# VectorE's own sums of rows over l held back and made in groups behind TensorE's rounds of sums, in a recommendation tower on one core

## The chip, the core and the metric

The kernel runs on one core of a Trainium2 chip. The metric is the device time of one execution in microseconds, the median of the runs shown. A profiled execution gives the trace; times in it count from the start of its span.

## What is computed

```python
e = stack([tbl_f[ids[:, f]] for f in range(32)], axis=1)   # 512 x 32 x 64
z[b, p] = sum_kl e[b, i_p, k] * w[p, k, l] * e[b, j_p, l]  # 496 pairs i < j
h = concatenate([z, dense_ctx], axis=1)                    # 512 x 512
h = maximum(h @ W_top1 + b_top1, 0.0)
h = maximum(h @ W_top2 + b_top2, 0.0)                      # 512 x 256
y = h @ W_top3                                             # 512 x 1
```

Everything is float32. Nearly all of the work is the 496 bilinear forms of 64 x 64.

## The kernel before

The batch of 512 is done in two halves of 256. Embeddings are gathered by GpSimd's indirect DMAs (L435), four for each pair of fields m and half, and TensorE transposes them (L639) so that ScalarE can put them into `e_pairs` with k in the partitions (L477; every second pair also into `e_moved`, L483). This is the step `fields`; 32 of them, numbered 0 to 31 here over both halves.

The bilinear forms are done in 128 works, each of which fills two PSUM slots of seven, a slot being 128 x 512. There are two kinds.

- An **item** (64 in all) puts w in as the matmul's weights, so that l is in the partitions (L625). VectorE multiplies each of its slots with the fields j into `products` (L549), a ring of 12, and TensorE itself sums over l by a matmul with a selector into `z_ps` (L704). That sum is made in rounds of 8 entries (an item has 2 entries), 16 rounds in all; round n sums entries 8n to 8n+7, that is items 4n to 4n+3, and waits for the product of the last of them. A round is placed when one further item has been placed beyond those that it sums. Between the last of its items and the round stand also the duos that fell in between.
- A **duo** (64 in all) puts the fields in as weights, so that the batch is in the partitions (L676). VectorE multiplies each of its slots with the gathered fields into `rows` (L565), a ring of 12 units (a duo has two units; duo 8,9 holds units 8 and 9). Then each unit is reduced over l, outside PSUM, by one of three engines: ScalarE (L491: eight passes with an accumulator, 73 units), GpSimd (L450 to L454: halvings, 14 units, only after its gathers), or VectorE (L572: one tensor_reduce, 41 units). The step is ("reduce", u).

`schedule()` (L147) writes the whole order down beforehand, as a list STEPS that all engines walk, each taking its own steps in that order. It keeps planned clocks (`now`) and chooses the reducer of each unit from the backlog that the plan sees (`reduce_next`, L194). In the kernel before, a unit's reduction stands in the list two works behind its duo, whoever makes it. `sums` (L182) appends a round, and the copy of `z_ps` behind the last round of a half.

TensorE fills slots in the order of the list and waits for a slot to be free, that is for the product seven slots back (L605). VectorE waits, ahead of a product, for its slot to be filled, for the ring of products (L547) or of rows (L563: unit u - 12 reduced), and then goes on to whatever stands next in the list. `rows_z` (L708) waits for all reductions of a half, the first layer follows (L728, L734), the second (L743) and the last (L751). For the first half these steps are spread between the works of the second; for the second half they stand at the end, with rounds 14 and 15 among them.

The order before around rounds 7 to 10 and 12, as `schedule()` gives it. I is an item, D a duo by its units, r a reduction by unit and by engine (a ScalarE, d VectorE, p GpSimd), F a `fields` step, S a round:

```
... D52,53 I31 r50a r51d F19 F20 D54,55 r52d r53a I32 S7 copy_z_0 F21 F22 D56,57 r54d r55a I33
D58,59 r56a r57d D60,61 I34 r58a r59a D62,63 r60a r61d I35 F23 I36 clear_z_1 S8 r62d r63a F24
D64,65 D66,67 I37 r64a r65a D68,69 r66d r67a I38 D70,71 r68a r69d rows_z_0 I39 I40 S9 r70a r71d
F25 F26 I41 D72,73 D74,75 dense_1_0_0 I42 r72a r73a D76,77 r74d r75a D78,79 I43 r76a r77d
F27 F28 I44 S10 r78d r79a dense_1_0_1 D80,81 ...
... I49 r90d r91p D92,93 D94,95 I50 r92a r93a D96,97 r94p r95a dense_2_0_0 D98,99 I51 r96a r97p
D100,101 r98d r99a D102,103 I52 S12 r100p r101a dense_2_0_1 D104,105 ...
```

Of the kernel before, what the change touches and what calls it, by code (L numbers as in the profile page):

```python
# [23 lines left out]
ROW_RING = 12  # L24
# [23 lines left out]
DENSE_EVERY = 5  # L48
# [32 lines left out]
ENTRIES = 2 * len(ITEMS)  # L81
UNITS = 2 * len(DUOS)
# [64 lines left out]
def schedule():  # L147

    steps, who = [], []
    now = {"pe": 0.0, "dve": 0.0, "act": 0.0, "pool": GATHERS_END}
    freed, made, unit_made = [0.0] * SLOTS, [], []
    taken = items = duos = summed = cleared = placed = 0
    turn = 0.0
    dense = [("rows_z", 0)] + [("dense_1", 0, n) for n in range(N1 // P)]  # L160
    dense += [("dense_2", 0, n) for n in range(N2 // P)] + [("dense_3", 0)]

    def run(engine, ready, time):
        now[engine] = max(now[engine], ready) + time
        return now[engine]

    def landed(x):
        return FIRST_LANDED + LANDED_EVERY * x

    def moved_free():  # L170

        x = taken - 4
        return x < 0 or x % 2 == 0 or items > len(ITEMS) * (x // MS) + ITEMS.index(("left", x % MS))

    def take_fields():
        nonlocal taken
        steps.append(("fields", taken // MS, taken % MS))
        done = run("pe", max(landed(taken), freed[-SLOTS]), TRANSPOSES)
        freed.append(run("act", done, EVACUATE * (1 + taken % 2)))
        taken += 1  # L180

    def sums(count):  # L182
        nonlocal summed, cleared
        h = summed // ENTRIES
        if cleared == h:
            steps.append(("clear_z", h))
            cleared += 1
        steps.append(("sum", summed, count))
        run("pe", made[summed + count - 1], SWITCH + SUM * count)
        summed += count  # L190
        if summed == ENTRIES * (h + 1):
            steps.append(("copy_z", h))

    def reduce_next():  # L194
        u = len(who)
        ready = unit_made[u]
        engine = "dve"
        if u < 2 * UNITS - 2:
            for other in ("act", "pool"):
                if now[other] <= ready + BACKLOG[other]:  # L200
                    engine = other
                    break
        run(engine, ready, REDUCE[engine])
        who.append(engine)
        steps.append(("reduce", u))

    def work(step, times):
        done = run("pe", freed[1 - SLOTS], BLOCKS)
        steps.append(step)
        for _ in range(2):  # L210
            times.append(run("dve", done, PRODUCT))
            freed.append(times[-1])

    due = [0]
    while items < 2 * len(ITEMS) or duos < 2 * len(DUOS):
        if taken < HALVES * MS and now["pe"] >= landed(taken) and moved_free():
            take_fields()
            continue
        can_item = items < 2 * len(ITEMS) and taken > MS * (items // 32) + ITEMS[items % 32][1]
        can_duo = duos < 2 * len(DUOS) and taken > MS * (duos // 32) + 2 * DUOS[duos % 32][0] + 1  # L220
        if can_item and can_duo:
            left_items, left_duos = 2 * len(ITEMS) - items, 2 * len(DUOS) - duos
            turn += left_duos / (left_duos + max(left_items - LAST_ITEMS, 0))
            take_duo = turn >= 1
            turn -= take_duo
        elif can_item or can_duo:
            take_duo = can_duo
        else:
            take_fields()
            continue  # L230
        if take_duo:
            work(("duo", *divmod(duos, 32)), unit_made)
            duos += 1
        else:
            work(("item", *divmod(items, 32)), made)
            items += 1
        placed += 1
        while 2 * items - SUM_LAG - summed >= SUM_BATCH:
            sums(SUM_BATCH)
        due.append(2 * duos)  # L240
        while len(who) < due[max(0, placed - REDUCE_LAG)]:
            reduce_next()
        if dense and len(who) >= UNITS + 4 and summed >= ENTRIES and placed % DENSE_EVERY == 0:
            steps.append(dense.pop(0))
            run("pe", 0.0, 4 * BLOCKS / 2)
    while len(who) < 2 * duos:
        reduce_next()
    steps += dense
    steps += [("rows_z", 1)] + [("dense_1_rows", 1, n) for n in range(N1 // P)]
    while summed < 2 * items:  # L250
        sums(min(SUM_BATCH, 2 * items - summed))
    steps += [("dense_1", 1, n) for n in range(N1 // P)]
    steps += [("dense_2", 1, n) for n in range(N2 // P)] + [("dense_3", 1)]
    return steps, who


def dlrm_tower(nc, dense_ctx, ids, tables, W_top1, b_top1, W_top2, b_top2, W_top3, w, out):
    STEPS, REDUCERS = schedule()
    W1_RUNS, EMPTY = runs_of_w1()
    item_at = places_of_items()  # L260
# [514 lines left out]
```

How the kernel before makes its waits and increments, by code:

```python
        def wait_filled(engine, s, odd=None):  # L385
            engine.wait_ge(slot_filled, filled_at[s if odd is None else (s, odd)] + 1)
# [1 line left out]
        def wait_product(engine, s, odd):  # L389
            engine.wait_ge(products_ready, made_at[s, odd] + 1)
# [10 lines left out]
        @block.sync  # L401
# [3 lines left out]
                for i in range(FIELDS - 2):  # L405
                    j = max(RANGES[r], 2 * (i // 2 + 1))
                    k = RANGES[r + 1] - j
                    if k > 0:
                        sp.dma_start(weights[64 * (i % 2):64 * (i % 2) + 64, place(i, j):place(i, j) + k, :],
                                     w[pair(i, j):pair(i, j) + k, :, :].rearrange("p k l -> k p l")
                                     ).then_inc(weights_loaded[r], 16)
            sp.dma_start(w2_sb[:], W_top2.rearrange("(t p) n -> p t n", p=P)).then_inc(w1_loaded, 16)
            for row, k, bank, at, c in W1_RUNS:
                sp.dma_start(w1_sb[at:at + k, bank, c, :], W_top1[row:row + k, :]).then_inc(w1_loaded, 16)
            sp.wait_ge(y_ready, 2)
            sp.dma_start(out.rearrange("n o -> o n"), y_sb[:]).then_inc(y_stored, 16)
            sp.wait_ge(y_stored, 16)
# [1 line left out]
        @block.gpsimd  # L419
        def _(pool):
            pool.wait_ge(constants_ready, 3)
            pool.affine_select(out=identity[:], in_=identity[:], compare_op=ALU.not_equal, fill=1.0,
                               base=0, pattern=[[-1, P]], channel_multiplier=1).then_inc(identity_ready, 1)
            pool.wait_ge(ids_loaded, 16)
```

## Time and profile before

| | us |
|---|---|
| three runs, median | 251.03 |
| lowest and highest | 249.53, 251.05 |
| the profiled execution's own time | 250.69 |
| its span in the trace | 248.9 |
| granted TensorE clock over the span | 0.986 of full |

Rows of a timeline give start, duration, engine, line, operation, output and inputs, count of instructions merged, and in brackets the idle time before with what ended it. Instructions merged in one row overlap, so a row of four products of some 0.68 us lasts less than four times that. TensorE's float32 matmuls show as two instructions each: a work is 8, a round is 16. In rows of stretches the figures behind the stretch are its length, then busy time and count of each engine, the granted clock as a share of full speed, the DMA share and GB/s.

### The profile page before, as it was taken

The page shows a single profiled execution, that of the slowest core. Times are in us where ns is not written, and L with a number is a line of the kernel's source. Part 1 is how long each engine was busy: PE and PEld are TensorE (multiplying, and loading weights), DVE is VectorE, ACT ScalarE, POOL GpSimd, SP SyncE. Part 2 cuts the span into 40 slices and gives each one's busy share as a digit, 9 for nine tenths or more (in the row PEclk, how much of TensorE's full clock was granted, in tenths as well). Part 3 has the DMA queues.
Part 4 walks back from the last instruction along what each step waited for, and adds up shares of the span by engine and source line. Part 5 has one row for each costly group of instructions (what it writes and reads, how often), then busy time and mean ns, then how long its engine had stood idle before and what let it go on. Part 6 is the DMA issues. An engine that isn't in the chain of part 4 may idle for free.

```text
span 248.9 us, 5448 instructions
## 1 busy us (share of the span) xinstructions
PE 211.9 (85%) x1496; PEld 141.9 (57%) x1496; DVE 183.8 (74%) x323; ACT 165.7 (67%) x1232; POOL 151.8 (61%) x217
## 2 busy tenths in 40 slices
PE   0118798699999989899998969999899999969886
PEld 0004454476575857557573836658586666834663
DVE  4004246499999999999999796859959699996410
ACT  0030111185989999899999691989939999991021
POOL 4777777777777777777777777713727634740000
PEclk9999999889999999999999999999999999997999
DMA  4999989983213211111111111100000000000000
GB/s 77 181 178 209 205 184 200 211 189 67 54 38 94 50 33 26 26 30 26 28 29 26 29 29 26 29 12 0 3 1 3 3 1 3 0 1 3 0 0 0
DMA packets 40922, 14.35 MB, mean 58 GB/s; under 512 B 37820, under 2 KB 38332, under 8 KB 40893
## 3 DMA queue, kind: packets, MB, share of 16 engines
q1 hardware_dynamic: 33916, 9.51, 20.8%
q0 software_dynamic: 4096, 4.20, 8.8%
q10 hardware_dynamic: 2880, 0.30, 1.1%
q8 instruction: 12, 0.20, 0.3%
q14 instruction: 18, 0.14, 0.2%
HBM read 14.00 MB, written 0.00 MB: 56 GB/s over the span
## 4 chain that ended last, share of the span: by engine, by line
PE 30%; DVE 29%; issue 21%; POOL 12%; ACT 4%; DMA 3%; DVEq 0%; ACTq 0%
DVE rows L565 14%; POOL gathered L435 12%; DVE products L549 10%; PE z_ps L704 7%; PE slots L676 7%; PE slots L625 6%; DVE row_sums L572 4%; PE slots L728 3%; PE slots L734 3%; ACT rows L491 2%; PE slots L743 2%; DMA gathered<-in_tbl,ids_sb 2%; DMA ids_sb<-in_ids 1%; PE slots L639 1%; PE slots L751 1%
## 5 line engine op out<-in xcount | busy, mean ns | idle before, releaser
L491 ACT ACTIVATE rows<-rows 128x64 f32<-128x64 f32 x584 | 139.7, 242 | 11.8 <-DVE rows L565 11.7
L435 POOL DMA_INDIRECT gathered<-in_tbl,ids_sb x128 | 121.0, 945 | 40.1 <-issue 36.6
L549 DVE TENSOR_TENSOR products<-slots,e_pairs 128x512 f32<-128x512 f32 x128 | 81.2, 680 | 39.9 <-PE slots L625 33.5
L491 ACT ACTIVATION_READ_ACCUMULATOR rows<-rows 128x1 f32 x584 | 110.0, 188 | 0.0
L565 DVE TENSOR_TENSOR rows<-slots,gathered 128x512 f32<-128x512 f32 x128 | 80.8, 680 | 9.0 <-PE slots L676 8.2
L625 PE MATMUL slots<-e_pairs,weights 64*128 64x256 f32 x448 | 75.8, 415 | 1.6 <-ACT e_moved L483 0.9
L676 PE MATMUL slots<-weights,e_pairs 64*128 64x256 f32 x512 | 73.7, 393 | 2.9 <-DVE rows L565 1.6
L676 PEld LDWEIGHTS slots<-weights,e_pairs 64*128 64x128 f32 x512 | 52.7, 189 | 16.4 <-issue 7.5
L625 PEld LDWEIGHTS slots<-e_pairs,weights 64*128 64x128 f32 x448 | 49.5, 197 | 17.4 <-issue 8.0
L450 POOL TENSOR_TENSOR rows<-rows 128x256 f32<-128x256 f32 (+4 forms) x70 | 27.7, 396 | 28.5 <-DVE rows L565 24.1
L704 PE MATMUL z_ps<-products,selector 128*32 128x512 f32 x256 | 31.7, 613 | 7.7 <-DVE products L549 7.6
L639 PE MATMUL slots<-identity,gathered 128*128 128x128 f32 x64 | 15.1, 319 | 21.2 <-DMA gathered<-in_tbl,ids_sb 20.8
L477 ACT ACTIVATE e_pairs<-slots 128x256 f32<-128x256 f32 x32 | 12.0, 374 | 29.7 <-PE slots L639 29.5
L639 PEld LDWEIGHTS slots<-identity,gathered 128*128 128x128 f32 x64 | 7.4, 146 | 35.5 <-issue 16.6
L572 DVE TENSOR_REDUCE row_sums<-rows 128x8 f32<-128x512 f32 x41 | 27.3, 674 | 0.0
L704 PEld LDWEIGHTS z_ps<-products,selector 128*32 128x32 f32 x256 | 6.8, 110 | 22.6 <-issue 11.2
L625 PE MATMUL slots<-e_pairs,single_weights 64*128 64x256 f32 x32 | 11.5, 443 | 0.0
L625 PE MATMUL slots<-e_moved,single_weights 64*128 64x256 f32 x32 | 10.9, 424 | 0.0
L477 ACT ACT_TABLE_LOAD x1 | 1.3, 1283 | 14.3 <-issue 14.3
L728 PE MATMUL slots<-z_sb,w_sb 128*128 128x256 f32 x32 | 8.2, 395 | 0.8 <-ACT z_sb L505 0.8
L734 PE MATMUL slots<-z_sb,w_sb 128*128 128x256 f32 x32 | 7.8, 382 | 0.7 <-ACT z_sb L499 0.7
L510 ACT ACTIVATE h_sb<-slots,b_sb 128x256 f32<-128x256 f32 x6 | 2.8, 467 | 8.4 <-PE slots L734 8.4
(35 smaller groups left out, 64.7 us busy)
## 6 DMA issues: line engine op xcount, KB each, us to landing
weights<-in_L_rec_w SPq DMA_DIRECT2D x48, 128.0 KB
gathered<-in_tbl,ids_sb POOLq DMA_INDIRECT x128, 2.5
weights<-in_L_rec_w SPq DMA_DIRECT2D x10, 64.0 KB
weights<-in_L_rec_w SPq DMA_DIRECT2D x6, 96.0 KB
w_sb<-in_W_top SPq DMA_DIRECT2D x1, 512.0 KB
w_sb<-in_W_top SPq DMA_DIRECT2D x32, 2.0 KB
w_sb<-in_W_top SPq DMA_DIRECT2D x24, 4.0 KB
weights<-in_L_rec_w SPq DMA_DIRECT2D x10, 32.0 KB
```

The lines of the kernel that those rows point to most:

```text
L435: pool.indirect_dma_start(out=gathered[:, x % GATHER_RING, t, f, :], out_offset=None, in_=tables[2 * m + f], in_offset=bass.IndirectOffset ...
L450: nc.gpsimd.tensor_tensor(of[:, :, 0:k], of[:, :, 0:k], of[:, :, k:2 * k], ALU.add).then_inc(rows_halved, 1)
L491: last = nc.scalar.activation(of, of, ACT.Copy, accum_out=row_sums_of(u)[:, t, k:k + 1])
L549: nc.vector.tensor_tensor(products[:, e % PRODUCT_RING, :].rearrange("p (c b) -> p c b", c=2), slot(s, odd).rearrange("p (c b) -> p c b", ...
L565: nc.vector.tensor_tensor(rows[:, u % ROW_RING, :, :, :].rearrange("p t (s f) k -> p t s (f k)", s=2), slot(s, odd).rearrange("p (t s k) - ...
L572: nc.vector.tensor_reduce(row_sums_of(u), rows[:, u % ROW_RING, :, :, :], mybir.AxisListType.X, ALU.add).then_inc(rows_reduced["dve"], 1)
L625: return nc.tensor.matmul(slot(s, odd)[:, HALF * c:HALF * c + HALF], weights_of.rearrange("k p l -> k (p l)"), fields, start=True, stop=True)
L639: last = nc.tensor.transpose(slot(s)[:, P * t:P * t + P], gathered[:, x % GATHER_RING, t, :, :].rearrange("p f k -> p (f k)"), identity[:])
L676: last = nc.tensor.matmul(slot(s, odd)[:, HALF * t:HALF * t + HALF], e_pairs[half:half + 64, a, HALF * h + P * t:HALF * h + P * t + P], we ...
L704: last = nc.tensor.matmul(z_ps[32 * q:32 * q + 32, :], selector[:, 31 - r:63 - r], products[:, e % PRODUCT_RING, :], start=False, stop=Tru ...
L728: nc.tensor.matmul(slot(s)[:, 0:HALF], w1_sb[:, 1, c, P * n:P * n + P], z_sb[:, 1, HALF * c:HALF * c + HALF], start=c == 0, stop=False, sk ...
L734: last = nc.tensor.matmul(slot(s)[:, 0:HALF], w1_sb[:, 0, c, P * n:P * n + P], z_sb[:, 0, HALF * c:HALF * c + HALF], start=False, stop=c == 1,
```

## The change

Reductions that fall to VectorE are no longer put into the list at once but kept in `held`. They are let out, oldest first, behind each round of sums; ahead of a duo that needs their place in the ring of rows; when the last duo of a half has been placed and its reductions are chosen; and at the end. The choice of engine for each unit, and the place of all other steps, stay as they are. The condition for placing a step of the first half's layers counts the units chosen less those held.

```diff
-    steps, who = [], []
+    steps, who, held = [], [], []
...
         steps.append(("sum", summed, count))
         run("pe", made[summed + count - 1], SWITCH + SUM * count)
         summed += count
+        release(len(who))
...
         who.append(engine)
-        steps.append(("reduce", u))
+        if engine == "dve":
+            held.append(u)
+        else:
+            steps.append(("reduce", u))
+
+    def release(before):
+
+        while held and held[0] < before:
+            steps.append(("reduce", held.pop(0)))
...
         if take_duo:
+
+            release(2 * duos + 4 - ROW_RING)
             work(("duo", *divmod(duos, 32)), unit_made)
...
         while len(who) < due[max(0, placed - REDUCE_LAG)]:
             reduce_next()
-        if dense and len(who) >= UNITS + 4 and summed >= ENTRIES and placed % DENSE_EVERY == 0:
+        if 2 * duos in (UNITS, 2 * UNITS):
+            release(len(who))
+        if dense and len(who) - len(held) >= UNITS + 4 and summed >= ENTRIES and placed % DENSE_EVERY == 0:
...
     while len(who) < 2 * duos:
         reduce_next()
+    release(len(who))
```

## Rows read from the trace of the kernel before

**Rows 1.** The page, part 1: busy time, share of the span, count

```profile
PE 211.9 (85%) x1496; PEld 141.9 (57%) x1496; DVE 183.8 (74%) x323; ACT 165.7 (67%) x1232; POOL 151.8 (61%) x217
```

**Rows 2.** Stretches of 20 us: length, then PE, PEld, DVE, ACT, POOL, clock, DMA

```profile
60.00:80.00 20.00, 19.93 (x150) 13.16 (x146) 20.00 (x34) 17.53 (x139) 15.13 (x17) 1.00 0.28 62
...
180.00:200.00 20.00, 19.52 (x142) 14.83 (x144) 14.36 (x25) 15.32 (x115) 10.94 (x31) 1.00 0.01 2
200.00:220.00 20.00, 18.98 (x151) 13.68 (x150) 20.00 (x34) 19.71 (x160) 10.86 (x30) 1.00 0.01 2
```

**Rows 3.** Groups by line and shape: VectorE's own sums of a unit

```profile
L572 DVE TENSOR_REDUCE row_sums<-rows 128x8 f32<-128x512 f32 x41 | 27.3, 674 | 0.0
```

**Rows 4.** Timeline of VectorE, the rows behind a gap, and one run of four products

```profile
95.81 1.29 DVE L565 TENSOR_TENSOR rows<-slots,gathered 128x512 f32<-128x512 f32 x2 [0.56 <-PE slots L676]
...
124.73 1.29 DVE L565 TENSOR_TENSOR rows<-slots,gathered 128x512 f32<-128x512 f32 x2 [0.65 <-ACT e_pairs L477]
...
138.51 2.49 DVE L565 TENSOR_TENSOR rows<-slots,gathered 128x512 f32<-128x512 f32 x4 [1.75 <-PE slots L676]
...
146.88 2.47 DVE L549 TENSOR_TENSOR products<-slots,e_pairs 128x512 f32<-128x512 f32 x4
...
151.91 1.29 DVE L549 TENSOR_TENSOR products<-slots,e_pairs 128x512 f32<-128x512 f32 x2 [1.97 <-PE slots L625]
...
167.19 1.29 DVE L565 TENSOR_TENSOR rows<-slots,gathered 128x512 f32<-128x512 f32 x2 [2.72 <-PE slots L676]
...
183.44 1.29 DVE L549 TENSOR_TENSOR products<-slots,e_pairs 128x512 f32<-128x512 f32 x2 [3.14 <-ACT e_pairs L477]
...
199.27 2.48 DVE L565 TENSOR_TENSOR rows<-slots,gathered 128x512 f32<-128x512 f32 x4 [2.38 <-PE slots L676]
```

**Rows 5.** Timeline of TensorE: rounds of sums that waited, and works that stalled

```profile
57.23 1.13 PE L625 MATMUL slots<-e_pairs,weights 64*128 64x256 f32 x8
...
58.66 1.14 PE L676 MATMUL slots<-weights,e_pairs 64*128 64x256 f32 x8
...
135.02 1.92 PE L704 MATMUL z_ps<-products,selector 128*32 128x512 f32 x16 [0.96 <-DVE products L549]
...
148.21 1.93 PE L704 MATMUL z_ps<-products,selector 128*32 128x512 f32 x16 [1.85 <-DVE products L549]
...
159.61 1.88 PE L625 MATMUL slots<-e_pairs,weights 64*128 64x256 f32 x8
162.15 1.92 PE L704 MATMUL z_ps<-products,selector 128*32 128x512 f32 x16 [0.66 <-DVE products L549]
...
185.74 1.37 PE L676 MATMUL slots<-weights,e_pairs 64*128 64x256 f32 x8
...
192.30 1.14 PE L676 MATMUL slots<-weights,e_pairs 64*128 64x256 f32 x8 [0.48 <-ACT h_sb L515]
...
219.12 0.91 PE L676 MATMUL slots<-weights,e_pairs 64*128 64x256 f32 x5 [1.02 <-DVE rows L565]
...
224.50 2.82 PE L704 MATMUL z_ps<-products,selector 128*32 128x512 f32 x16 [1.86 <-DVE products L549]
```

**Rows 6.** The gathers' line: duration, first and last start; issue to landing

```profile
L435 POOL DMA_INDIRECT gathered<-in_tbl,ids_sb x128: 940/944/1091, 3.3 to 162.0; - x128
...
DMA to landing us min/median/max: 2.4/2.5/5.0
```

**Rows 7.** The chain that ended last: start, duration, what

```profile
185.96 5.84 ACT rows L491 x48
```

**Rows 8.** Stretches of 2 us (columns as in rows 2): the granted clock is third last

```profile
146.00:148.00 2.00, 0.36 (x2) 0.00 (x0) 2.00 (x4) 2.00 (x16) 1.67 (x2) 1.00 0.20 33
...
224.00:226.00 2.00, 1.50 (x12) 0.49 (x16) 2.00 (x4) 0.94 (x8) 0.00 (x0) 0.85 0.00 0
226.00:228.00 2.00, 2.00 (x12) 0.67 (x6) 0.83 (x2) 0.00 (x0) 0.00 (x0) 0.50 0.00 0
228.00:230.00 2.00, 2.00 (x18) 1.70 (x16) 0.74 (x2) 0.00 (x0) 0.00 (x0) 0.80 0.04 8
```

## The prediction

> **What bounds the kernel now.** I read the page's busy shares first [rows 1], then the stretches of 20 us [rows 2], then each engine's timeline. TensorE is busy for 85% and VectorE for 74%, but not at the same limit all the time. From 52.7 to 122 us VectorE is at or near all of its time (20.00 of 20 in 60:80). From 122 to 199 us it has gaps of up to 3 us (14.36 busy in 180:200), and there TensorE is the fuller one (19.52). From 199.27 to 226.8 us VectorE has no gap (20.00 in 200:220) [rows 2].
>
> VectorE's own sum of a unit takes 674 ns, and there are 41 of them [rows 3]. A product takes about as long, and each begins before the last has ended: four products in a row last 2.47 us (at 146.88 [rows 4]), so one begins (2.47 - 0.67) / 3 = 0.60 us after another. I count every instruction of VectorE at 0.60 us, a pair at 1.20.
>
> Call the round that sums entries 8n to 8n+7 round n. Rounds 5 to 15 start at 92.3, 107.8, 121.0, 135.0, 148.2, 162.1, 178.0, 194.2, 208.8, 224.5 and 235.8. The gaps of VectorE stand behind them: 0.56 us at 95.81, 0.65 at 124.73, 1.75 at 138.51, 1.97 at 151.91, 2.72 at 167.19, 3.14 at 183.44, 2.38 at 199.27 [rows 4]. A round takes 1.92 us and the first pair of slots behind it another 1.1, so the slots filled ahead of it run out. Ahead of the same rounds TensorE waits for VectorE: 0.96, 1.85, 0.66 us at rounds 8, 9, 10, and 1.86 us at round 14 [rows 5]. It waits for the product of the round's last entry, with one more item already issued.
>
> **What the change does to the order.** Only VectorE's order changes: which engine sums which unit is the same, and TensorE's, ScalarE's and GpSimd's steps keep theirs. No instruction is added or taken away: 41 sums of 0.60 us remain. Followed by the rule of the diff, 28 of them come to stand behind rounds: unit 3 behind round 2; 6, 7, 11 behind 3; 15, 19, 20 behind 4; 25, 28, 30 behind 5; 36, 37, 39 behind 6; 49, 51, 52 behind 7; 62 behind 8; 66, 69 behind 9; 71, 74, 77 behind 10; 85 behind 11; 98 behind 12; 106, 111 behind 13; 126, 127 behind 14. The other 13 are let out earlier, by the ring of rows (4, 13, 23, 33, 43, 45, 78, 90) or by the end of a half (54, 57, 61 in one group just ahead of the item that round 8 waits for, 118, 119 ahead of that of round 14).
>
> The value of an edit is therefore VectorE's gap that it fills, and only as far as the round itself starts earlier. If the round doesn't, a sum that moves into the gap gives nothing.
>
> **Up to 122 us: 0.** VectorE is never free, so an order gives nothing, and it can cost. Unit 4 stood ahead of item 13, units 6 and 7 ahead of duo 8,9. VectorE ends duo 6,7 at 56.33; item 12 and unit 3 take 1.8 more, so without unit 4 it reaches item 13 at 58.1, while TensorE fills it from 57.23 to 58.36, and duo 8,9 is filled from 58.66 to 59.72 [rows 5]: gaps of 0.33 and 0.18, about 0.5 us lost. From there TensorE is ahead by more than a pair at every step I followed. The gap of 0.56 at 95.81 goes, since 25, 28 and 30 stand in it: together 0.
>
> **Round 7: -0.7.** Units 49, 51, 52 fall behind the round, 1.8 us of work. VectorE ended item 32 at 124.0 before, behind the three sums; now it ends it at 122.2 and the sums at 124.0, while the round starts up to 1.2 us earlier (item 31 is made that much sooner) and TensorE has duo 56,57 ready by 123.5 instead of 124.6. The gap of 0.65 goes. (Its row names ScalarE, but the slot of duo 56,57 was filled at 124.6 as well.) The fields are there in time: 128 gathers start from 3.3 to 162.0, one in 1.25 us, and land 2.5 us after [rows 6], so the later of the two pairs taken behind round 7, pair 22, has its last at 3.3 + 91 x 1.25 + 0.9 + 2.5 = 120.5, and TensorE took it at 123.2. Later pairs have more slack.
>
> **Round 8: 0.** The sums 54, 57, 61 still come ahead of its item, now as a group. The product comes when it came before. TensorE, which gets its slots earlier, now waits once for about 2 us instead of 0.96 + 0.43 and some short stalls.
>
> **Round 9: -1.2.** Units 66 and 69 stood ahead of item 39, on which TensorE waited 1.85 us [rows 4, 5]. Both now stand behind. The product comes 1.2 us earlier, and TensorE has its work done by then (0.65 us would be left of its wait). VectorE then does 66 and 69 in the gap of 1.97.
>
> **Round 10: -0.6.** Unit 74 is gone from ahead of item 43. TensorE had 0.66 of wait and stalls of some 0.7 us in the item before it (8 matmuls in 1.88 us at 159.61, against 1.13 for the same at 57.23 [rows 5]). Units 71, 74 and 77 go into the gap of 2.72. Unit 71 was in a gap already, which is why this doesn't give more.
>
> **Round 11: 0.** Unit 78 takes the place of 85 ahead of item 47. TensorE is continuous from 164 to 177.3.
>
> **Round 12: -0.6.** Unit 90 at 184.65 stood ahead of duo 92,93. ScalarE starts its three sums (48 instructions, 5.84 us) as soon as that is made, its second layer's output comes behind them, and TensorE waits 0.48 us for that at 192.30 [rows 5, 7]. All of it moves up 0.6 us: 0.48 of wait, and more than the rest from a stall at duo 96,97 ahead of it (1.37 us for 8 matmuls at 185.74 [rows 5], against 1.0), which needs the slot that duo 92,93 frees. Unit 90 then falls between other products that are not late.
>
> **From 199.27 on: 0.** VectorE is continuous until item 59 is made (224.4), and the same four sums (106, 111, 118, 119) lie in it before and after. Behind item 59 the chain is round 14, three items, the second layer set, 24.4 us, with the same steps.
>
> **Sum.** 0.7 + 1.2 + 0.6 + 0.6 = 3.1 us. Against the profiled execution's own 250.69 us that is 247.6. The median of the runs shown is 251.03, 0.3 more, so 247.9.
>
> Bounds of what isn't in the trace: the cover by TensorE's lead up to 122 us can be worth 0.5 either way. The gain at rounds 9, 10 and 12 is at most what TensorE loses there, 1.85 + 1.36 + 0.9 = 4.1 instead of 2.4 us, and at least nothing, if another engine is late next. (1.85 is the wait, 1.36 = 0.66 + 0.7, 0.9 = 0.48 + 0.4.)
>
> **The clock.** The granted clock was 0.50 in 226:228, 0.85 in 224:226 and 0.80 in 228:230 [rows 8], that is 2 x (0.50 + 0.15 + 0.20) = 1.7 us of TensorE's work, behind waits of 1.02 and 1.86 us [rows 5]; 0.50 is the lower level, 1.2 GHz. In 146:148, where TensorE waited 1.85 us once, it stayed at 1.00 [rows 8]. The change moves waiting together: about 2 us ahead of round 8, 3 ahead of round 14. I take one fall, as before. The Trainium skill (TensorE: Matmul & The Clock Gate, section "Part 1: The HAM clock gate") says that idling brings TensorE back to half its clock; by it the longer wait ahead of round 8 speaks for a fall there too. The trace bears it out at one place and not at the other.
>
> **Rivals.**
> A second fall, at round 8. TensorE has to catch up there (round 8 and three works behind it at half speed), and VectorE has a gap behind it of 1.75 us that only unit 62 shortens, so the price is the full 1.7: 249.3, or 249.6 by the median. For it: the wait is as long as the one that came before the fall; against: the 1.85 us at round 9.
>
> No fall at all, or one that meets less work: -3.1 - 1.7, so 246.2 by the median. Against: TensorE's wait ahead of round 14 grows from 1.86 to about 3 us.
>
> The gain goes elsewhere. The product comes earlier, but the round doesn't, because TensorE itself or ScalarE (17.53 and 19.71 of 20 us busy in 60:80 and 200:220 [rows 2]) is late next. Only the 0.7 of round 7 is then left, against 0.5 lost early: 250.8. For it: ScalarE's queue is full, and it makes the fields ready. Against: of VectorE's gaps behind rounds two name ScalarE, 0.65 and 3.14 [rows 4], the others TensorE.
>
> Slower: VectorE runs dry ahead of the rounds. Single sums spread between products gave TensorE time to stay ahead; bunched behind the rounds they leave products at 1.20 us a pair against TensorE's 0.87 to 0.97 plus 0.4 to 0.6 for each set of fields. The place is the first works behind each group. At 0.5 us, as at items 13 and 8,9, and over rounds 2 to 13, it costs 12 x 0.5 = 6.0 us, against 3.1 gained: 253.9. It decides from 0.26 us a round. Against: behind a group of three TensorE has had 1.8 us to get ahead, and my following of the steps shows it only once.
>
> **How the numbers follow.** Forecast 0.47, second fall 0.20, no fall 0.11, gain elsewhere 0.13, slower 0.09. A measurement here tells about 1% from no change, 248.5 us. The forecast lies 0.6 below that, so a tenth of it lies above, and the second fall lies above but for 0.02: faster 0.47 x 0.9 + 0.11 + 0.02 = 0.55; slower 0.08, the dry case but for its mildest part; the rest, 0.37, within 1%. The range reaches from the case without a fall (246.2, a little more for luck at round 12: 246.0) to the case with little gain (250.8).
>
> **What would show it.** Right: VectorE's gaps behind rounds 9 and 10 shrink to about 1.4 and 1 to 2 us, those at 95.81 and 124.73 are gone; round 9 starts at about 146.3, round 10 at 159.6, round 12 at 191.1, round 14 at 221.4, and the distance from round 14 to the end stays 24.4. Three lone sums stand behind each group's round. Wrong: a granted clock under 1.00 between 130 and 140 us; gaps of VectorE between 60 and 120; round 9 at 147.5 or later though item 39 is made by 146.2; or the distance from round 14 to the end other than 24.4 by more than 1 us.

## The result and the profile after

| | before | changed |
|---|---|---|
| median of 20 runs, us | 250.62 | 247.65 |
| lowest, highest | 249.21, 252.10 | 246.01, 250.19 |
| profiled execution, its span | 250.69, 248.9 | 249.84, 248.0 |

The ratio is 0.9876, 95% interval 0.9852 to 0.9900: 3.0 us less, where 3.1 were forecast (247.9). Medians are over all executions, ratios only over those within 1.5% of the quickest of their kernel (18 of the changed kernel's 20, 4 of e6's 12). The profiled execution of the changed kernel is one of its three longest (249.6, 249.84, 250.19; the other 17 lie from 246.0 to 248.4), and its trace shows a reason. Another series of the same kernel on another chip gave 249.06, ratio 0.9922 (0.9884 to 0.9959), with seven of twelve runs at 249.0 to 249.8 (e11 below). So the size of the gain moves between 0.8% and 1.2%. TensorE's clock, which falls in some executions and not in others, can move it by that much, as the traces below show; that it is what did is not shown, as a run without a trace doesn't tell where its clock fell.

In the changed kernel the lines are 14 higher: VectorE's products are L563 and L579, its own sums L586, TensorE's rounds L718. Starts of the rounds, from the timelines:

| | round 7 | 8 | 9 | 10 | 11 | 12 | 13 | 14 | end of span |
|---|---|---|---|---|---|---|---|---|---|
| before | 121.03 | 135.02 | 148.21 | 162.15 | 177.96 | 194.22 | 208.83 | 224.50 | 248.9 |
| to the next | 13.99 | 13.19 | 13.94 | 15.81 | 16.26 | 14.61 | 15.67 | 24.4 | |
| changed | 119.18 | 133.62 | 148.48 | 161.83 | 177.64 | 193.31 | 207.65 | 223.65 | 248.0 |
| to the next | 14.44 | 14.86 | 13.35 | 15.81 | 15.67 | 14.34 | 16.00 | 24.35 | |

The changed kernel's timeline of TensorE, the rows that answer to those of [rows 5]:

```profile
133.62 3.64 PE L718 MATMUL z_ps<-products,selector 128*32 128x512 f32 x16 [2.14 <-DVE products L563]
...
148.48 1.92 PE L718 MATMUL z_ps<-products,selector 128*32 128x512 f32 x16 [1.26 <-DVE products L563]
...
191.38 1.14 PE L690 MATMUL slots<-weights,e_pairs 64*128 64x256 f32 x8 [0.23 <-ACT h_sb L529]
...
223.65 2.40 PE L718 MATMUL z_ps<-products,selector 128*32 128x512 f32 x16 [3.05 <-DVE products L563]
```

TensorE waited 2.14 us at once ahead of round 8, where it had waited 0.96, and the round then took 3.64 us instead of 1.92. Round 9's wait is down from 1.85 to 1.26, round 14's up from 1.86 to 3.05. The changed kernel's timeline of VectorE, beside [rows 4]:

```profile
56.26 1.29 DVE L563 TENSOR_TENSOR products<-slots,e_pairs 128x512 f32<-128x512 f32 x2 [0.26 <-ACT e_pairs L491]
...
123.35 1.27 DVE L579 TENSOR_TENSOR rows<-slots,gathered 128x512 f32<-128x512 f32 x2
...
139.96 2.48 DVE L579 TENSOR_TENSOR rows<-slots,gathered 128x512 f32<-128x512 f32 x4 [4.60 <-PE slots L690]
...
152.18 1.29 DVE L563 TENSOR_TENSOR products<-slots,e_pairs 128x512 f32<-128x512 f32 x2 [1.38 <-PE slots L639]
...
166.87 1.29 DVE L579 TENSOR_TENSOR rows<-slots,gathered 128x512 f32<-128x512 f32 x2 [2.12 <-ACT rows L505]
...
198.35 2.48 DVE L579 TENSOR_TENSOR rows<-slots,gathered 128x512 f32<-128x512 f32 x4 [1.54 <-PE slots L690]
```

The gap of 0.65 ahead of duo 56,57 is gone (123.35, no bracket), and so is that of 0.56 at 95.81; one of 0.26 at item 13 (56.26) is new. Those behind rounds 9, 10 and 12 shrank from 1.97, 2.72 and 2.38 to 1.38, 2.12 and 1.54. Behind round 8 it grew from 1.75 to 4.60. The changed kernel's stretches of 2 us there (columns as in rows 2, clock third last):

```profile
132.00:134.00 2.00, 0.38 (x4) 0.20 (x8) 2.00 (x4) 1.96 (x14) 1.59 (x2) 0.70 0.17 31
134.00:136.00 2.00, 2.00 (x12) 0.39 (x8) 1.36 (x3) 1.08 (x10) 1.39 (x3) 0.50 0.08 18
136.00:138.00 2.00, 2.00 (x12) 0.48 (x6) 0.00 (x0) 0.08 (x1) 1.70 (x2) 0.50 0.18 33
138.00:140.00 2.00, 2.00 (x12) 1.65 (x14) 0.04 (x1) 0.30 (x1) 1.39 (x3) 0.59 0.09 16
```

TensorE is granted 0.50 there, 1.2 GHz, from within the wait to 139.6 us, 6.8 us in all. This is the rival "a second fall, at round 8" in one execution.

Rounds 9, 12 and 14 so started at 148.5, 193.3 and 223.7 us, some 2 us behind the forecast's 146.3, 191.1 and 221.4; the steps from one round to the next are nearer to it than the starts.

### The profile page after: what moved, and what is told of

Same layout as the page of the kernel before. It is cut to its first block, busy times and chain, and to the rows that moved or that the text cites. A ratio compares the mean times of both kernels' runs of the same rounds, so it can differ in the third digit from the quotient of the medians.

```text
span 248.0 us, 5448 instructions
## 1 busy us (share of the span) xinstructions
PE 211.9 (85%) x1496; PEld 141.8 (57%) x1496; DVE 183.7 (74%) x323; ACT 165.6 (67%) x1232; POOL 151.8 (61%) x217
## 4 chain that ended last, share of the span: by engine, by line
PE 33%; DVE 27%; issue 19%; POOL 12%; ACT 5%; DMA 3%; DVEq 0%
DVE rows L579 12%; POOL gathered L449 12%; DVE products L563 10%; PE slots L690 8%; PE z_ps L718 8%; PE slots L639 7%; ACT rows L505 5%; DVE row_sums L586 4%; PE slots L742 3%; PE slots L748 3%; PE slots L757 2%; DMA gathered<-in_tbl,ids_sb 2%; PE slots L653 1%; DMA ids_sb<-in_ids 1%; DVEq L401 0%
## 5 line engine op out<-in xcount | busy, mean ns | idle before, releaser
L563 DVE TENSOR_TENSOR products<-slots,e_pairs 128x512 f32<-128x512 f32 x128 | 81.1, 679 | 38.3 <-PE slots L639 38.0
L579 DVE TENSOR_TENSOR rows<-slots,gathered 128x512 f32<-128x512 f32 x128 | 80.2, 678 | 9.5 <-PE slots L690 7.3
L690 PE MATMUL slots<-weights,e_pairs 64*128 64x256 f32 x512 | 74.9, 398 | 0.8 <-DVE rows L579 0.6
L639 PE MATMUL slots<-e_pairs,weights 64*128 64x256 f32 x448 | 74.1, 414 | 1.3 <-ACT e_moved L497 1.0
L718 PE MATMUL z_ps<-products,selector 128*32 128x512 f32 x256 | 33.0, 635 | 8.9 <-DVE products L563 8.7
L586 DVE TENSOR_REDUCE row_sums<-rows 128x8 f32<-128x512 f32 x41 | 26.1, 671 | 0.0
L718 PEld LDWEIGHTS z_ps<-products,selector 128*32 128x32 f32 x256 | 6.9, 112 | 24.6 <-DVE products L563 11.9
```

Of the source, the lines that this page charges most:

```text
L563: nc.vector.tensor_tensor(products[:, e % PRODUCT_RING, :].rearrange("p (c b) -> p c b", c=2), slot(s, odd).rearrange("p (c b) -> p c b", ...
L579: nc.vector.tensor_tensor(rows[:, u % ROW_RING, :, :, :].rearrange("p t (s f) k -> p t s (f k)", s=2), slot(s, odd).rearrange("p (t s k) - ...
L586: nc.vector.tensor_reduce(row_sums_of(u), rows[:, u % ROW_RING, :, :, :], mybir.AxisListType.X, ALU.add).then_inc(rows_reduced["dve"], 1)
L639: return nc.tensor.matmul(slot(s, odd)[:, HALF * c:HALF * c + HALF], weights_of.rearrange("k p l -> k (p l)"), fields, start=True, stop=True)
L690: last = nc.tensor.matmul(slot(s, odd)[:, HALF * t:HALF * t + HALF], e_pairs[half:half + 64, a, HALF * h + P * t:HALF * h + P * t + P], we ...
L718: last = nc.tensor.matmul(z_ps[32 * q:32 * q + 32, :], selector[:, 31 - r:63 - r], products[:, e % PRODUCT_RING, :], start=False, stop=Tru ...
```

## The experiments

Each is compared with the kernel before on the same chip; e1 to e4 on one (before 250.69), e5, e6, e8 and e9 on another (250.59), and e5 again, e7, e10, e11 on a third (250.96). All keep the work and the order of every engine but VectorE, but for e7, which adds matmuls. The diffs are against the changed kernel. The table has each one's median, its ratio to the kernel before with the interval, and the distances between starts of rounds in its one trace, with the waits of TensorE ahead of three rounds (bold: the clock fell in that stretch; behind round 14 it fell in all of them but e3). All are in us.

| | median | ratio | 8 to 9 | 9 to 10 | 11 to 12 | 14 to end | waits ahead of 8, 9, 14 |
|---|---|---|---|---|---|---|---|
| e1 middle only | 246.97 | 0.9823 (0.9781-0.9864) | 12.00 | 13.35 | 15.67 | 24.4 | 0.96, 1.26, 1.86 |
| e2 without middle | 252.06 | 1.0040 (1.0003-1.0078) | 13.18 | **16.81** | 16.26 | 25.3 | 2.14, 1.85, 3.05 |
| e3 no group ahead of 8 | 247.44 | 0.9849 (0.9808-0.9890) | 12.00 | 13.36 | 15.67 | 22.7 | 0.96, 1.26, 3.05 |
| e4 group behind 8 | 244.45 | 0.9762 (0.9709-0.9814) | 12.00 | 13.35 | 15.68 | 24.3 | 0.37, 1.26, 3.05 |
| e5 both groups behind | 243.21 | 0.9698 (0.9652-0.9744) | 12.00 | 13.35 | 15.69 | 24.4 | 0.36, 1.26, 1.86 |
| e6 ahead of the item | 255.33 | 1.0082 (1.0014-1.0151) | **14.78** | **16.79** | 15.68 | 24.3 | 2.14, 2.45, 3.05 |
| e8 three grouped | 251.96 | 1.0062 (1.0028-1.0096) | **14.67** | 13.94 | 16.26 | 24.4 | 2.14, 1.85, 1.86 |
| e9 early only | 250.04 | 0.9959 (0.9923-0.9995) | 13.19 | 13.95 | 16.26 | 24.3 | 0.96, 1.85, 1.86 |

### e1: the middle alone

```diff
-        if engine == "dve":
+        if engine == "dve" and 64 <= u < 104:
```

> The kernel before with only VectorE's sums of units 64 to 103 held and released as in the changed kernel (rounds 9 to 12). My theory: it gives the steps of rounds 9, 10 and 12 alone, 1.2 + 0.6 + 0.6 = 2.4 us less than before, about 248.2 us; distances between starts of rounds 8-9, 9-10 and 11-12 are 12.0, 13.35 and 15.67 us instead of 13.19, 13.94 and 16.26. Rival (the early releases and the gaps that vanish up to 125 us are what counts): within 0.7 us of the kernel before, and distances as before. Rival (grouping itself makes sums cheaper): the sums behind rounds 9 to 12 show under 0.60 us each.

The distances came out as worked out, to 0.01 us, and those ahead of round 8 as before. The rows of e1's TensorE timeline, beside 135.02 and 148.21 of [rows 5]:

```profile
135.13 1.92 PE L718 MATMUL z_ps<-products,selector 128*32 128x512 f32 x16 [0.96 <-DVE products L563]
...
147.13 1.92 PE L718 MATMUL z_ps<-products,selector 128*32 128x512 f32 x16 [1.26 <-DVE products L563]
```

The span is 246.6 against 248.9, 2.3 us less. The median fell by 3.7, 1.3 more than expected, and nothing in the trace explains that. The granted clock of the six runs is 0.990 on average, that of the kernel before on this chip 0.980, so the clock was down for less time in them; at which place is not on record. Grouping doesn't make the sums cheaper: two in a row last 1.27 us, three 1.86, so they stand 0.60 us apart.

### e2: the rest without the middle

```diff
-        if engine == "dve":
+        if engine == "dve" and not 64 <= u < 104:
```

> The changed kernel with VectorE's sums of units 64 to 103 put at once, as before. My theory: only the 0.7 us (in the trace up to 1.0) of rounds 5 to 8 is left, about 249.9 us, and some runs are 2 to 3 us longer still, because TensorE's wait ahead of round 8 is still bunched (granted clock 0.5 behind it). Rival (grouping as such): about 248.5.

That missed by 2 us: it is slower than the kernel before, 252.06, with runs from 249.8 to 255.4. Its trace has TensorE's waits of 2.14 and 1.85 us ahead of rounds 8 and 9, and here the clock fell behind the second:

```profile
133.69 1.92 PE L718 MATMUL z_ps<-products,selector 128*32 128x512 f32 x16 [2.14 <-DVE products L563]
...
146.87 3.64 PE L718 MATMUL z_ps<-products,selector 128*32 128x512 f32 x16 [1.85 <-DVE products L563]
```

The same wait of 2.14 us let round 8 run at full clock in this execution and at half in the changed kernel's. So the wait alone doesn't settle whether the clock falls. I had expected a fall in "some runs". Ten of e2's twelve are above 250.9, and their granted clock is 0.972 on average against 0.980 of the kernel before, so there were more falls than before; in how many runs can't be counted from that.

### e8 and e9: the two parts of e2 by themselves

e8 groups three units ahead of item 35 and changes nothing else:

```diff
-        if engine == "dve":
+        if engine == "dve" and u in (54, 57, 61):
```

> The kernel before with nothing changed but units 54, 57 and 61, which stand in one group just ahead of item 35 (VectorE does the same work ahead of it). My theory (a bunched wait lets the clock fall): without a fall all distances as before, TensorE's wait ahead of round 8 is 2.14 us instead of 0.96; with one, which should come in a good part of the runs, 2.9 us more; median 251 to 252, upper runs near 253.5. Rival (the falls come at random, whatever the waits): median and spread as the kernel before, 250.7.

e9 holds only what is early:

```diff
-        if engine == "dve":
+        if engine == "dve" and u < 54:
```

> The kernel before with only the sums of units below 54 held (rounds 2 to 7). My theory as predicted: 0.7 us less than the kernel before, 250.0; VectorE's gap of 0.65 behind round 7 is gone, and the wait ahead of round 8 is 0.96 us. Second theory, after e1 (2.4 expected, 3.7 measured): the early part gives nothing or costs, because VectorE loses 0.3 to 0.8 us at item 13 and duo 8,9: 250.7. TensorE's clock ahead of 52 us differs from run to run and moves both alike.

Both came out as the first theory has it. e8 costs 1.4 us (251.96, up to 254.03), with the same instructions and the same work of VectorE ahead of item 35. Over its twelve runs the granted clock is 0.974 on average, over the 29 of the kernel before on this chip 0.983. The row of its round, of VectorE's gap behind, and the clock (0.62 in the 2 us that follow):

```profile
134.47 3.41 PE L718 MATMUL z_ps<-products,selector 128*32 128x512 f32 x16 [2.14 <-DVE products L563]
```

```profile
139.44 2.48 DVE L579 TENSOR_TENSOR rows<-slots,gathered 128x512 f32<-128x512 f32 x4 [3.24 <-PE slots L690]
```

```profile
134.00:136.00 2.00, 1.53 (x8) 0.40 (x12) 2.00 (x4) 1.98 (x15) 1.39 (x3) 0.52 0.08 16
```

From round 3 on all other distances of e8 are those before. e9 gives 0.55 us (250.04), against 0.7 forecast, the gap ahead of duo 56,57 gone and a new one of 0.79 at item 13 (57.73). The three parts give -3.7 (e1) + 1.4 (e8) - 0.55 (e9) = -2.9, where the changed kernel measured -3.0. That they meet is in part luck: they leave out the sums from unit 104 on, each is uncertain by about 1 us, and the changed kernel's second series gave -1.9.

### e3: the three units spread as before

```diff
-        if engine == "dve":
+        if engine == "dve" and u not in (54, 57, 61):
```

> The changed kernel with units 54, 57 and 61 put at once, spread as before, instead of in one group ahead of item 35. My theory: round 8 starts when it does in the changed kernel, TensorE's wait ahead of it is about 1 us with short stalls before, instead of 2.14 at once, and the clock stays at 1.00 there; the median is that of the changed kernel or up to 0.5 under it (247.2 to 247.7), and no run lies above 249. Rival (the fall of the clock has nothing to do with the bunched wait): the same share of runs near 250 as in the changed kernel, where 3 of 20 were over 249.5.

247.44, no run above 247.97. That fits, but seven runs without one near 250 don't tell much against three in twenty of the changed kernel. e8 carries the point that the bunched wait costs time. The trace shows no fall behind 32 us, and its last part is 22.7 us instead of 24.4: 1.6 us is what the fall at the end costs in the others. It did not come here, though TensorE waited 3.05 us ahead of round 14.

### e4 and e5: the last groups behind the round too

```diff
-        if engine == "dve":
+        if engine == "dve" and u % UNITS < UNITS - 2:
...
-        if 2 * duos in (UNITS, 2 * UNITS):
-            release(len(who))
-        if dense and len(who) - len(held) >= UNITS + 4 and summed >= ENTRIES and placed % DENSE_EVERY == 0:
+        if dense and len(who) >= UNITS + 4 and summed >= ENTRIES and placed % DENSE_EVERY == 0:
```

This is e5. In e4 the release stays for the end of the second half, so that 118 and 119 stand ahead of item 59 still. The changed condition for the layers' steps keeps their places, so that only VectorE's sums move.

> The changed kernel with units 54, 57 and 61 behind round 8 instead of ahead of item 35 (unit 62, which the second half's first steps wait for, stays as before). My theory, a sum counts by whether it stands ahead of the awaited item or behind the round: item 35's product comes 1.8 us earlier, TensorE doesn't wait ahead of round 8, no fall of the clock there, VectorE's gap behind round 8 is under 0.3 us; 1.8 us less than the changed kernel, about 245.8 us. Rival (TensorE or ScalarE is late next, so that a sum moved there gives nothing): 247.6 as the changed kernel.

> As e4, and units 118 and 119 behind round 14 too instead of ahead of item 59. My theory: item 59's product comes 1.2 us earlier, TensorE's wait ahead of round 14 is 1.85 us instead of 3.05, and the distance from round 14 to the end stays 24.4 (24.3): 1.2 us less than e4, about 243.2. Rival (the end is set by the reductions that rows_z waits for, or TensorE was late anyway): 244.4 as e4.

e4 is at 244.45, e5 at 243.21. In e4's timelines of TensorE and VectorE round 8 comes 1.8 us sooner behind round 7 (12.67 us, changed kernel 14.44), and VectorE goes from item 36 through four sums into duo 64,65 with no gap, where the changed kernel had 4.60 and the one before 1.75:

```profile
130.59 1.92 PE L718 MATMUL z_ps<-products,selector 128*32 128x512 f32 x16 [0.37 <-DVE products L563]
```

```profile
129.19 2.53 DVE L563 TENSOR_TENSOR products<-slots,e_pairs 128x512 f32<-128x512 f32 x4
131.59 2.52 DVE L586 TENSOR_REDUCE row_sums<-rows 128x8 f32<-128x512 f32 x4
134.07 2.48 DVE L579 TENSOR_TENSOR rows<-slots,gathered 128x512 f32<-128x512 f32 x4
```

In e5 round 14 comes 14.82 behind round 13, in e4 16.01: the 1.2 us of two sums. A second series of e5 gave 243.03, ratio 0.9693 (0.9643 to 0.9743). This is the version that beats both kernels, the one before by 3% and the changed one by 2% (243.03 against 249.06 on one chip).

### e6: the same groups on the other side

```diff
+        awaited = ("item", *divmod((summed + count - 1) // 2, ENTRIES // 2))
+        own = [k for k, s in enumerate(steps) if s[0] == "reduce" and who[s[1]] == "dve"]
+        at = max(steps.index(awaited), own[-1] + 1 if own else 0)
+        while held and steps.index(("duo", *divmod(held[0] // 2, UNITS // 2))) < at:
+            steps.insert(at, ("reduce", held.pop(0)))
+            at += 1
         steps.append(("sum", summed, count))
```

> The same groups as in the changed kernel, but put ahead of the awaited item instead of behind the round (66, 69 ahead of item 39, 71, 74, 77 ahead of item 43, 85 ahead of item 47; where the ring lets them out, as there). My theory, the side of the round counts and not the grouping: rounds 8 to 9 is 13.19 us as in the kernel before, 9 to 10 14.6 to 15.2 instead of 13.35, 10 to 11 up to 16.4 instead of 15.81; slower than before by some 1 us and, with more bunched waits, more falls of the clock: 251.5 to 253.5. Rival (grouping itself helps): about 247.6.

255.33, slower than I expected and nearly 8 us over the changed kernel, with groups of the same size. TensorE waits 2.14, 2.45 and 2.44 us ahead of rounds 8, 9 and 10, and all three run slowed in the trace (2.60, 3.59 and 3.44 us instead of 1.92); the rows of the second and the third:

```profile
147.36 3.59 PE L724 MATMUL z_ps<-products,selector 128*32 128x512 f32 x16 [2.45 <-DVE products L569]
...
164.15 3.44 PE L724 MATMUL z_ps<-products,selector 128*32 128x512 f32 x16 [2.44 <-DVE products L569]
```

The median is 1.8 us above the top of what I expected, and ten of its twelve runs lie above 254. By the medians it is 1.9% slower than the kernel before.

### e7: matmuls in the wait, e10: early units spread, e11: the changed kernel again

e7 is e5 with this:

```diff
                     first, count = s[1:]
+                    if first in (72, 112):
+                        wait_product(pe, *of_entry(first + 5))
+                        for _ in range(4):
+                            nc.tensor.matmul(z_ps[0:31, :], selector[:, 0:31],
+                                             products[:, (first + 5) % PRODUCT_RING, :],
+                                             start=False, stop=True, skip_group_check=True)
```

> The kernel of e5 with four matmuls more in TensorE's wait ahead of rounds 9 and 14 (some 0.95 us of its 1.26 and 1.86). They add zero to z_ps: the weights are columns of the selector that hold only zeros. Theory (what TensorE does in the wait decides the fall): the fall behind round 14, which the trace of e5 shows, is gone, 1.0 us less than e5 where it came, about 242.5, and the spread is narrower. Rival (such matmuls don't count, or the fall has another cause): as e5, 243.2, or up to 0.3 more.

> The kernel of e5 once more, for comparison on one chip with e7, e10 and the changed kernel: 243.2, as before.

In e7's trace the clock doesn't fall behind round 14 (1.00 from 218 to 226), where e5's second trace has this:

```profile
220.00:222.00 2.00, 2.00 (x12) 0.22 (x4) 2.00 (x4) 0.38 (x4) 0.00 (x0) 0.50 0.00 0
```

One trace doesn't show that the matmuls did it, as e3's has no fall there either, with nothing in the wait. The granted clock of all runs speaks for it: 0.993 on average over e7's six (0.985 to 1.000), 0.984 over e5's twelve (0.972 to 1.000).

But the time went up, to 246.04, against 242.5 or 243.2 expected: both theories missed. The four matmuls did not take 0.95 us. In e7's timeline their eight instructions hold TensorE for some 3.0 us from 143.33 on, until the round goes on at 146.39, against 1.92 for sixteen of a round:

```profile
143.33 3.19 PE L714 MATMUL z_ps<-products,selector 128*31 128x512 f32 x7
...
146.39 2.28 PE L722 MATMUL z_ps<-products,selector 128*32 128x512 f32 x13
```

So they outlast the wait of 1.26 us, and rounds 8 to 10 take 27.44 us, 2.1 more than in e5 (25.35). At the end it is even: rounds 13 to 15 take 26.01 against 26.17, which has e5's fall in it. What the fill would give if it fitted wasn't tried.

> The kernel of e5 with the sums of units below 12 put at once, as in the kernel before. Theory (the early gap at items 13 and duo 8,9 is a loss that is never made good, as VectorE has no other gap up to round 8): VectorE's gap of 0.80 at 57.1 us is gone and the rest moves up by up to 0.8: about 242.5. Rival (another gap opens in its place, as the 0.56 behind round 5): 243.2.

e10 adds `and u >= 12` to e5's condition. 243.60, the rival's side. VectorE's gap at 57 us is gone and one of 0.42 opened at 70.46, ahead of item 17; the rest doesn't show in a difference between 243.0 and 243.6.

> The changed kernel once more, as it is, on the chip of e5, e7 and e10: 247.65 as in its 20 runs, with some runs near 250 where the clock falls behind round 8; a trace without that fall would show rounds 8 to 9 at 12.0 us instead of 14.86.

249.06, not 247.65. Seven of the twelve runs lie above 249.0, and its trace has the fall behind round 8 again (13.59 us to round 9). If the runs above 249 are those with the fall, this series has it in seven of twelve and the first in three of twenty; why they differ stays open. The count is an estimate, because falls ahead of 52 us also move a run's time. Nine of the traces (the changed kernel's two, e2 to e4, both of e5, e7 and e9) have the same order up to round 7, and there round 7 starts between 117.92 (e4) and 120.62 us (e5's second). The two of them with full speed from 32 us on have it at 117.92 and 118.13, the five with a fall within 44 to 54 us at 119.18 to 120.62. From round 3 on the distances agree, so this difference stays to the end.

## Why the prediction was right

**The terms.** Round 7, -0.7: VectorE began duo 56,57 at 123.35 instead of 124.73, of which 0.40 stems from the start of its unbroken work (52.34 instead of 52.74), so 1.0; by itself (e9) the early part gave 0.55, as VectorE's new gap at item 13 is 0.79 there and only 0.26 in the changed kernel's trace. Round 9, -1.2: 12.00 instead of 13.19 in e1 and e3. The size is right and its split is not: the prediction leaves 0.65 us of TensorE's wait, 1.26 were left, and the other 0.6 was a stall at items 39 and 40 that went. Round 10, -0.6: 13.35 instead of 13.94. The wait stayed (0.66 and 0.67); all of it came out of the item before, 1.29 us instead of 1.88. Round 11, 0: 15.81 both. Round 12, -0.6: 15.67 instead of 16.26, of which the wait for ScalarE gave 0.25 (0.48 to 0.23), where the prediction counts all 0.48, and the stall at duo 96,97 gave 0.34 (1.37 to 1.03). From round 12 to round 14, 0: 30.34 against 30.28, though split otherwise (14.34 and 16.00). From round 14 on, 0: 24.35 against 24.4.

**The clock.** This is the term that was mis-sized, and a sign that the prediction names for being wrong came in the trace: a granted clock under 1.00 between 130 and 140 us. I kept one fall and gave a second a chance of 0.20 and a price of 1.7 us, from the granted clock in [rows 8]. Its price depends on how long it lasts: 14.86 - 12.00 = 2.9 us in the changed kernel's trace and 2.9 behind round 9 in e2's, where the clock was down for 6.8 us, 1.6 in e11's and 1.5 in e8's, where it was down for 3.4. And, as an estimate from the times, it came in three of twenty runs of one series and seven of twelve of another. The Trainium skill (TensorE: Matmul & The Clock Gate, section "Part 1: The HAM clock gate") says that idling takes TensorE to half its clock; the traces agree for the level (0.50) and, from round 8 to round 14, for the place, at waits of 1.85 to 3.05 us. They also show that such a wait alone doesn't settle it: e2's of 2.14 us ahead of round 8 and e3's of 3.05 ahead of round 14 brought no fall.

So the order gives 2.4 us by the distances of rounds 9, 10 and 12 and 0.5 to 1.0 ahead of them, near the forecast's 3.1. That the median came so close to it is luck: two things that the sum leaves out cancel in the first series. e8 shows that bunching the wait ahead of round 8 costs 1.4 us, and e1 gained 1.3 us beyond its distances. That this gain comes from fewer falls, where the wait ahead of round 9 is shorter (1.85 to 1.26), is argued from the medians and the clock, not shown in a trace. In the second series they didn't cancel, and 1.9 us were left.

**Round 8.** I booked it as 0, rightly: it started 1.40 us earlier (133.62), as VectorE had begun duo 56,57 1.38 earlier. I didn't see that it was the largest gain lying open: the three units could stand behind the round. e4's median is 3.0 us under e3's on the same chip, 1.8 of it in the distance from round 7 to round 8; the rest is not explained.

**The rivals.** "The gain goes elsewhere" fell with e4 and e5, where each further sum moved behind a round gave its 0.6 us. "VectorE runs dry" is there at one or two places: 0.26 us ahead of item 13 in the changed kernel, 0.8 in e3, e4, e9, e11 and e5's first trace, 0.26 and 0.17 in e5's second, 0.42 ahead of item 17 in e10, and nowhere else up to round 8.

## What to carry to other kernels

Where two engines take turns in waiting, an instruction of the one costs its full time ahead of what the other waits for and nothing behind it, as long as it fits into the gap there: look for the awaited instruction, and move what isn't needed to its other side (0.60 us for each sum that e4 and e5 moved; VectorE's gaps up to 200 us added up to some 15 us in the kernel before). Short stalls spread over a stretch and one wait of the same total aren't the same for TensorE: one wait of 2.1 us instead of 0.96 and some stalls cost 1.4 us by the median.

## What was not expected of the hardware

TensorE's clock falls to 0.50 in some traces and not in others with the same wait, and a fall at rounds 8 to 14 costs 1.5 to 2.9 us; single traces are then compared by distances between rounds, not by spans. Before 52 us it falls as well, between 24 and 38 us, between 44 and 54, at both or at neither, and the distance from round 1 to round 2 was between 11.1 and 16.1 us over these traces.

The record of the granted clock isn't complete: in e5's first trace it says 1.00 at 34 to 36 us, where TensorE runs at half speed (round 0, at 35.41, takes 3.41 us instead of 1.90). Averages over runs, as those of e1, e2, e7 and e8, have this weakness.

Four matmuls of a 31-column weight into one part of `z_ps` took 3.0 us, and the eight of a round, which have 32 columns and go to its four parts in turn, 1.92. The cause wasn't tested by itself.
